# Routed experts: search in the turned scores, a gather of three bf16 parts, and 42 unread products

**Profiler page.** The page is one execution under the profiler, slowest core; times in us unless marked ns, Lnnn a source line. Parts: engine busy times, 40 slices in busy tenths (PEclk is TensorE's granted clock), DMA queues, the critical chain, the costliest instruction groups (busy, mean ns, idle before and its releaser), DMA issues. The chain is left out here.

```text
span 2534.5 us, 37035 instructions
## 1 busy us (share of the span) xinstructions
PE 2114.8 (83%) x13706; PEld 1248.4 (49%) x13716; DVE 1609.2 (63%) x3495; ACT 1422.4 (56%) x2088; POOL 780.9 (31%) x426
## 2 busy tenths in 40 slices
PE   4999999999999826668727786999979747999798
PEld 2666666666666522612313543444446633444367
DVE  5888788787877456631356654777623586877324
ACT  3777777777777552379661343466654152666551
POOL 3777787776867301142102203100000022000000
PEclk8999999999999957889958897799999876999999
DMA  2000000000000050062050211211010003110100
GB/s 74 1 5 1 3 5 1 1 6 1 1 3 1 1 170 1 23 153 51 3 168 1 72 45 46 73 40 40 10 34 1 1 8 89 50 39 21 35 1 18
DMA packets 43910, 82.11 MB, mean 32 GB/s; under 512 B 8963, under 2 KB 17811, under 8 KB 40723
## 3 DMA queue, kind: packets, MB, share of 16 engines
q1 hardware_dynamic: 43730, 79.74, 11.4%
HBM read 64.09 MB, written 14.88 MB: 31 GB/s over the span
## 5 line engine op out<-in xcount | busy, mean ns | idle before, releaser
L800 ACT ACTIVATE probs<-psum_banks 128x1024 f32<-128x1024 f32 (+3 forms) x544 | 442.6, 864 | 298.9 <-PE psum_banks L670 233.2
L1231 POOL TENSOR_SCALAR l0a_rows<-l0a_rows,l0a_rinv 128x1024 f32<-128x1024 f32 x160 | 454.4, 2845 | 188.3 <-DVE l0a_rinv L1193 184.5
L879 DVE TENSOR_REDUCE neg_max<-psum_banks 128x1 f32<-128x512 f32 (+3 forms) x672 | 406.1, 659 | 163.8 <-PE psum_banks L702 100.4
L1181 DVE TENSOR_REDUCE l0a_nmax<-psum_banks 128x1 f32<-128x1024 f32 x256 | 312.5, 1221 | 139.9 <-PE psum_banks L1075 138.0
L666 PE MATMUL psum_banks<-q_stack,k_stack 75*128 75x512 bf16 (+7 forms) x1216 | 284.0, 338 | 53.5 <-ACT probs L800 26.4
L1127 ACT ACTIVATE l0a_rows<-psum_banks,l0a_nmax 128x1024 f32<-128x1024 f32 x256 | 285.8, 1116 | 60.8 <-DVE l0a_nmax L1181 59.4
L698 PE MATMUL psum_banks<-k_stack,q_stack 72*128 72x128 bf16 (+3 forms) x1024 | 250.4, 326 | 47.7 <-DMA q_stack<-q_parts 42.1
L1089 PE MATMUL psum_banks<-packed,l0a_rows 128*128 128x128 f32 x2048 | 267.2, 274 | 2.0 <-POOL l0a_rows L1231 0.9
L1074 PE MATMUL psum_banks<-l0a_kh,l0a_qw 128*128 128x512 f32 x512 | 242.9, 474 | 21.5 <-POOL l0a_qw L1220 13.7
L1089 PEld LDWEIGHTS psum_banks<-packed,l0a_rows 128*128 128x128 f32 x2048 | 239.2, 141 | 42.3 <-issue 4.8
L686 PE MATMUL psum_banks<-probs,v_ones 128*32 128x512 f32 (+3 forms) x2432 | 240.3, 506 | 10.0 <-ACT o_sum L771 6.5
(11 more groups left out here) (285 smaller groups left out, 3475.3 us busy)
## 6 DMA issues: line engine op xcount, KB each, us to landing
q_stack<-q_parts SPq DMA_DIRECT2D x24, 576.0 KB
k_stack<-k_parts SPq DMA_DIRECT2D x48, 192.0 KB
qkv<-in_l0f_w SPq DMA_DIRECT2D x6, 1024.0 KB, 5.4
moe_b<-in_l0f_b SPq DMA_DIRECT2D x32, 128.0 KB, 3.7
k_stack<-k_eight SPq DMA_DIRECT2D x16, 256.0 KB
l1f_w<-in_l1f_w SPq DMA_DIRECT2D x16, 256.0 KB, 4.6
q_stack<-q_parts SPq DMA_DIRECT2D x32, 96.0 KB
q_parts<-parts SPq DMA_DIRECT2D x12, 256.0 KB
```

The lines of the kernel that those rows point to most:

```text
L800: act.activation(S.Pt[:, U % PBUFS, 2 * half:2 * half + 2, c0:HALF], PS[:, bank:bank + 2, c0:HALF], ACT.Exp).then_inc(exp_done, 1)
L879: dve.tensor_reduce(out, scores, AX, ALU.max, negate=True).then_inc(job_read, 1)
L1181: dve.tensor_reduce(R.nmax4[:, s % 4:s % 4 + 1], scores(s), AX, ALU.max, negate=True).then_inc(max_done, 1)
L1231: rows_divided.mark(pool.tensor_scalar(R.Pr[:, s % RING, :], R.Pr[:, s % RING, :], R.rinv4[:, s % 4:s % 4 + 1], None, ALU.mult))
```

**Timings so far.**

| what | value |
|---|---|
| median of the runs | 2540.05 us (2536.44 to 2541.36) |
| the profiled execution, its time and span | 2536.24 us, 2534.5 us |
| TensorE, VectorE, ScalarE, GpSimd busy | 83%, 63%, 56%, 31% of the span |
| granted TensorE clock, mean of the span | 0.906 |
| granted clock 978.6 to 1000.0 us (gather of the first routed layer) | 0.88 |
| granted clock 1325.0 to 1345.0 us (search of the second) | 0.50 |
| granted clock 1345.0 to 1359.0 us (its first gather) | 0.73 |
| L1547, VectorE, 128x1024, shortest and longest (GpSimd's L1531 runs beside some of them) | 804 and 1641 ns |
| GpSimd, f32 copy and tensor_tensor of 128x1024 elsewhere (L810, L818), means | 1194 and 2125 ns |

**Reference program.**

```python
def _L0_ffn_ref(x, gate_query, log_temp, w1, b1, w2, b2):
    B, N, D, E, DFF = (4, 256, 128, 16, 512)
    CAP = int(N * CAPACITY_FACTOR / E)                 # 32
    def _sinkhorn(logits, n_iters=6, tau=1.0):
        t = logits / tau
        for _ in range(n_iters):
            t = t - logsumexp(t, axis=-2, keepdims=True)
            t = t - logsumexp(t, axis=-1, keepdims=True)
        return jnp.exp(t)
    gate_logits = jnp.einsum('bnd,ed->ben', x, gate_query)
    affinity = _sinkhorn(gate_logits / jnp.exp(log_temp))
    gates, idx = jax.lax.top_k(affinity, CAP)
    expert_in = jnp.take_along_axis(x[:, None, :, :], idx[..., None], axis=2)
    h = jax.nn.gelu(jnp.einsum('becd,edf->becf', expert_in, w1) + b1[None, :, None, :])
    expert_out = jnp.einsum('becf,efd->becd', h, w2) + b2[None, :, None, :]
    out = jnp.zeros_like(x)
    out = out.at[jnp.arange(b)[:, None, None], idx].add(gates[..., None] * expert_out)
    return out
...
```

**Patch.** The scores are turned twice, into `psB` and into `psE` (banks 6 and 7). VectorE searches `psB` itself from the first round on. The negative row maximum is taken from the first MAX8, and ScalarE's Exp and Ln read `psE` while the search runs; the shift is applied as a bias when ScalarE forms the gates. GpSimd splits x into three bf16 parts ahead of the gather; the one-hot matrix is bf16, and each gather becomes 24 bf16 products in place of 8 f32 ones. Both gate products stand behind the first sequence's gather. Behind the turning, TensorE has 42 bf16 products of 128x512 into bank 0, which nobody reads.

```diff
--- before.py
+++ after.py
@@ -1292,10 +1292,13 @@
         PS = S.PS
 
 
-        with phase(S, 13) as (block, (lg, dve_done, to_act, from_act, tp, bc, spread, landed, i_ready, i_copied, marked,
-                                      gathered, g_ready)):
+        halves = S.Y.rearrange("p t c -> p (t c)").bitcast(BF16).rearrange("p (i t c) -> p i t c", i=2, c=P)
+        x_parts = (halves[:, 0], halves[:, 1], S.sb("x_third", [P, TT, P], BF16))
+        OHb = OH.rearrange("p b j s -> p (b j s)").bitcast(BF16).rearrange("p (n b j s) -> p n b j s", n=2, b=B, j=NT)[:, 1]
+        with phase(S, 14) as (block, (lg, dve_done, to_act, from_act, tp, bc, spread, landed, i_ready, i_copied, marked,
+                                      gathered, g_ready, x_split)):
             psl = PS[:, 0, 0:NT * R].rearrange("p (j r) -> p j r", r=R)
-            psB = PS[0:R, 2:4, :].rearrange("p a c -> p (a c)")
+            psB, psE = (PS[0:R, at:at + 2, :].rearrange("p a c -> p (a c)") for at in (2, 6))
             psv, psC, psS = PS[:, 1, 0:R], PS[0:R, 2, 0:P], PS[:, 3, 0:R]
 
             @block.sync
@@ -1328,9 +1331,13 @@
                     pe.wait_ge(bc, 3 * it + 3)
                     pe.matmul(psS, S.ones[:], colsum[:], start=True, stop=True).then_inc(tp, 1)
                 pe.wait_ge(bc, 3 * (SINK - 1) + 1)
-                for j in range(NT):
-                    m = pe.transpose(psB[:, j * P:(j + 1) * P], tA[:, j, :], S.ident[:])
-                m.then_inc(tp, 1)
+                for turned in (psB, psE):
+                    for j in range(NT):
+                        m = pe.transpose(turned[:, j * P:(j + 1) * P], tA[:, j, :], S.ident[:])
+                    m.then_inc(tp, 1)
+
+                for _ in range(42):
+                    pe.matmul(PS[:, 0, :], S.ident_b[:], S.tri_k[:], start=True, stop=True, skip_group_check=True)
 
                 def slots(i, b):
 
@@ -1343,9 +1350,25 @@
                 for b in range(B):
                     for j in range(NT):
                         pe.wait_ge(marked, NT * b + j + 1)
-                        m = pe.matmul(PS[:, b, :], S.XN[:, b * NT + j, :], OH[:, b, j, :], start=j == 0, stop=j == NT - 1)
+                        if j == 0:
+                            pe.wait_ge(x_split, 5 * b + 5)
+                        for i, part in enumerate(x_parts):
+                            m = pe.matmul(PS[:, b, :], part[:, b * NT + j, :], OHb[:, b, j, :], start=i + j == 0,
+                                          stop=i == 2 and j == NT - 1)
                     m.then_inc(gathered, 1)
-                    slots(1, b).then_inc(g_ready, 1)
+                    for gates_of in range(B if b == 0 else 0):
+                        slots(1, gates_of).then_inc(g_ready, 1)
+
+            @block.gpsimd
+            def _(pool):
+                own = Chain(pool, x_split)
+                for b in range(B):
+                    half = slice(NT * b, NT * (b + 1))
+                    x = S.XN[:, half, :]
+                    for part in x_parts[:2]:
+                        own.link(pool.tensor_copy(part[:, half, :], x))
+                        own.link(pool.tensor_tensor(x, x, part[:, half, :], ALU.subtract))
+                    own.mark(pool.tensor_copy(x_parts[2][:, half, :], x))
 
             @block.scalar
             def _(act):
@@ -1367,10 +1390,11 @@
                         act.wait_ge(tp, 3 * it + 3)
                         a.mark(act.activation(collog[:], psS, ACT.Ln))
                     else:
-                        a.link(act.activation(eB, psB, ACT.Exp, bias=nmB[:], accum_out=sB[:]))
+                        act.wait_ge(tp, 3 * it + 2)
+                        a.link(act.activation(eB, psE, ACT.Exp, bias=nmB[:], accum_out=sB[:]))
                         a.mark(act.activation(lB[:], sB[:], ACT.Ln))
                 act.wait_ge(to_act, k + 1)
-                a.mark(act.activation(top[:], top[:], ACT.Exp))
+                a.mark(act.activation(top[:], top[:], ACT.Exp, bias=nvB[:]))
                 for b in range(B):
                     act.wait_ge(i_ready, b + 1)
                     act.activation(IB[:, b * E0 * CAP:(b + 1) * E0 * CAP], PS[:, 4 + b, :], ACT.Copy).then_inc(i_copied, 1)
@@ -1427,18 +1451,20 @@
                     else:
                         dve.tensor_tensor(t3, t3, wide(mA), ALU.subtract).then_inc(bc, 1)
                         dve.wait_ge(tp, 3 * it + 1)
-                        dve.tensor_reduce(nmB[:], psB, AX, ALU.max, negate=True).then_inc(to_act, 1)
+                for r in range(CAP // 8):
+                    v8, left = top[:, 8 * r:8 * r + 8], aB if r else psB
+                    ch.link(dve.max(v8, left))
+                    if r == 0:
+                        dve.tensor_scalar(nmB[:], top[:, 0:1], -1.0, None, ALU.mult).then_inc(to_act, 1)
+                    if r == CAP // 8 - 1:
                         k += 2
                         dve.wait_ge(from_act, k)
+                        dve.wait_ge(to_act, 3 * SINK + 1)
                         ch.link(dve.tensor_tensor(nvB[:], nmB[:], lB[:], ALU.subtract))
-                        ch.link(dve.tensor_scalar(aB, psB, nvB[:], None, ALU.add))
-                for r in range(CAP // 8):
-                    v8 = top[:, 8 * r:8 * r + 8]
-                    ch.link(dve.max(v8, aB))
-                    ins = dve.max_index(idx[:, 8 * r:8 * r + 8], v8, aB)
+                    ins = dve.max_index(idx[:, 8 * r:8 * r + 8], v8, left)
                     if r < CAP // 8 - 1:
                         ch.link(ins)
-                        ch.link(dve.match_replace(aB, v8, aB, -3.0e38))
+                        ch.link(dve.match_replace(aB, v8, left, -3.0e38))
                     else:
                         ins.then_inc(to_act, 1)
                 k += 1
@@ -1455,7 +1481,7 @@
                 for b in range(B):
                     dve.wait_ge(i_copied, b + 1)
                     for j in range(NT):
-                        dve.tensor_scalar(OH[:, b, j, :], IB[:, b * E0 * CAP:(b + 1) * E0 * CAP], S.tokid[:, j:j + 1], None,
+                        dve.tensor_scalar(OHb[:, b, j, :], IB[:, b * E0 * CAP:(b + 1) * E0 * CAP], S.tokid[:, j:j + 1], None,
                                           ALU.is_equal).then_inc(marked, 1)
                     if b == 0:
                         dve.wait_ge(from_act, k)
```

**Forecast.** One chain of waits through VectorE, ScalarE and TensorE was taken as the bound in each routed layer. 4.9 + 0.9 + 6.2, about 12 us per layer, 24 in all, less 1 us, gave 2517 us; range 2508 to 2528 us.

**Outcome.** Run time stayed within half a per cent, down by 0.33%.

The changed kernel takes 2530.45 us (median of 6 runs, 2527.27 to 2533.88) against 2539.55 us of the kernel before in the same runs (2533.13 to 2543.88). The ratio is 0.9967, with a 95% interval of 0.9953 to 0.9981: faster by about 9 us, where 23 us were forecast. The profiled execution of the changed kernel took 2533.28 us, one of its longer ones.

The account below looks back on a forecast made before the run.

Parts of the forecast that it names:

- The term: Sinkhorn steps, both routed layers: VectorE slowed by GpSimd's splitting of x, 1 us taken off the whole gain.
- strongest way to slower: Sinkhorn steps: VectorE operations double beside GpSimd, 8 us per layer, on top of the products' overrun; 2552 us, slower 0.03.
- The search: Routed layers: MAX8 starts in the row-maximum reduction's place, about 0.6 us comes back; 4.9 us less per layer.
- The 42 unread products: TensorE during the search: 12 to 14 us, ending about when the search ends, leaving the clock high.
- the index spread: Behind the search in each routed layer: saves 0.9 us once the products leave the clock high.
- The gather of bf16 parts: Gathering chain with the wait for the second gates: ends some 6 us earlier, 6.2 us per layer in the sum.
- a clock that stays low: TensorE in routed layers: gathering gains only about 2 us, products overrun the search by 5 us; 2 us per layer, 2536 us.
- both mis-sized terms: Routed layers: 1 us off for VectorE slowed by GpSimd, and 42 products taking 12 to 14 us to the search's end.

**Why the prediction was right in direction and wrong in size.**

The main cause: GpSimd's splitting of x, which the change puts beside the Sinkhorn steps, holds up VectorE there. The kernel got 9.1 us faster and not 23 mostly for this reason. The forecast took 1 us off for this in the whole kernel; it cost 6.0 us in the first routed layer and 4.4 in the second, 10.4 in all, so 9.4 us more were gone than it had allowed. The stretch from the scaled scores to the turning of the last scores, which holds the Sinkhorn steps, went from 49.87 and 49.69 to 55.86 and 54.10 us. Put into the old kernel alone, the split made the stretch 54.63 and 54.23 us and the kernel slower, 2550.94 us against 2538.83. Moved behind the Sinkhorn steps by one wait, it left the stretch at 49.87 and 49.68 us, and the kernel took 2523.47 us, a ratio of 0.9923 where the change as made has 0.9967.

The term was seen and sized too low. The forecast named GpSimd's contention as its strongest way to slower, at 8 us per layer for VectorE operations that take twice as long, but put only 1 us into the sum, a figure for which it gave no row. The measured form was another one: an operation does not take twice as long, it waits to the end of the GpSimd operation that runs. A 128x16 operation of 0.17 us then costs 0.9 us beside a cast of 1.04 us and 2.0 us beside a subtraction of 2.13 us. Of the first layer's 6.0 us, 5.0 lie in the chain of eight such operations in the first of the six Sinkhorn steps, which took 6.80 us where the later steps take 1.77; GpSimd is done before the second step. The second layer lost less: GpSimd starts with the phase there too, VectorE gets its first scores 7.1 us after the start and not 5.0, and so 8.3 us of the split stand beside the Sinkhorn steps and not 10.5. That this is the reason was not tried by itself.

The Trainium skill, page "SBUF — State Buffer", section "Who interferes with whom", says that a VectorE instruction with two SBUF inputs contends with a GpSimd instruction that reads SBUF, that one in a mode that uses two ports (which tensor_scalar can enter) contends with GpSimd and whichever of the two issues first blocks the other for its whole length, and that tensor_reduce on trn2 never contends. The traces of the Sinkhorn steps agree: tensor_tensor and scalar_tensor_tensor went from 0.17 to 1.98 us and tensor_scalar from 0.17 to 0.97, TENSOR_REDUCE stayed at 0.42 us. They add that MAX8, FIND_INDEX8 and MATCH_REPLACE8 stay at 1.20 to 1.22 us. Not every tensor_scalar waits so: those of 128x1024 that the forecast took its doubling from, in the expert stage of the kernel before, took 0.80 to 1.64 us beside GpSimd operations of 3.79 to 4.32 us, and five of the ten kept to 0.80 to 0.81 us, each begun and ended while one GpSimd operation ran.

The search was right. VectorE was to start it where the row-maximum reduction had stood, which was to bring 4.9 us per layer; it brought 5.2 (from the turning to the cast of the indices, 21.61 to 16.38 us).

The 42 unread products were wrong in one step: they were to take 12 to 14 us, end about when the search ends and leave the clock high, which was to take 0.9 us per layer off the index spread (the products that bring the indices to all partitions). The clock was full before the first of them in the first layer and some 2.5 us after it in the second, they took 9.23 and 10.44 us, and TensorE was idle for 4.90 and 3.49 us before the spread. The clock was then 0.50 again, and the spread's products took 3.78 us as before. Without any unread products the kernel took 2529.58 us (ratio 0.9955, not to be told from 0.9967). With 58 the idle time was 1.56 and 0.81 us, the clock stayed up through the spread, and its products took 1.98 us in place of 3.78. So 1.9 us, 0.95 in each layer, were missed by the count of products, not by the idea. The Trainium skill, page "TensorE: Matmul & The Clock Gate", section "Why this matters for your kernels", warns that idle gaps between bursts of products lose the clock; here the clock was 0.50 after gaps of 3.49 and 4.90 us, and behind those of 0.81 and 1.56 us the spread ran at full clock, though the clock fell within the gather all the same.

The gather of bf16 parts was right for one layer and too high for the other: 6.2 us were forecast, 6.2 and 4.0 came. The 6.2 of the first layer is in part luck, as the forecast had the clock high and the gather began at 0.50. Nor did it hang on the unread products: without them the stretch was still 5.0 and 4.7 us shorter than before (17.35 and 16.76 us against 22.31 and 21.49), where the forecast put only 2 us for a clock that stays low; the clock rose to 1.00 while the first group of products ran. In the second layer of the changed kernel TensorE stayed at half clock for 8.8 us from the spread on, against 6.2 us in the first, and its first group of products ended 8.8 us after the first one-hot block, against 7.4. At full clock throughout, as it came out once with the split moved and 58 products, the stretch was 15.47 us.

Not in the forecast: the expert stage (the experts' products, behind the gather) gained 1.6 and 1.7 us, 23.8 to 22.2, because TensorE has its full clock all through it (1.00 in the window, 0.93 before, where it was 0.50 from 1000.90 to 1004.30 us) and is busy for 20.29 us in place of 21.87. Without these 3.3 us, on which no step of the forecast counted, the kernel would have gained less still.

The stretches together are 14.1 us shorter, and the medians differ by 9.1. The two profiled executions, whose stretches these are, differ by only 3.0 us in span (2534.5 and 2531.5). The difference lies for the most part behind the routed layers and is not settled. In the profiled executions the first products of the last two feed-forward stages take 23.17 us each before and 27.86 after, 9.4 us in all. The windows of both kernels (stretch, length, busy time of TensorE, its weight loads, VectorE, ScalarE and GpSimd, granted clock, DMA), before first:

```profile
1878.47:1901.64 23.17, 23.13 (x74) 12.33 (x75) 0.58 (x2) 13.24 (x22) 0.00 (x0) 0.93 0.00 0
2407.53:2430.70 23.17, 23.13 (x74) 12.33 (x75) 0.58 (x2) 13.24 (x21) 0.00 (x0) 0.93 0.00 1
```

```profile
1863.91:1891.77 27.86, 27.82 (x74) 14.44 (x75) 0.58 (x2) 13.24 (x21) 0.00 (x0) 0.77 0.00 0
2399.80:2427.66 27.86, 27.83 (x74) 14.44 (x75) 0.58 (x2) 13.24 (x21) 0.00 (x0) 0.77 0.00 1
```

The work is the same and the granted clock is 0.93 on average in the one and 0.77 in the other: in the changed kernel it was 0.50 once more from 1883.40 to 1890.00 and from 2419.30 to 2425.90 us, with TensorE busy throughout. The change edits nothing there. In the other five kernels the same two stretches take between 24.8 and 28.1 us, and in four of them the two differ by 3 us within one execution, as they do with the split alone, in which nothing of the gather is changed. That the change moved the clock's fall in these stages, or that the one profile of the kernel before was a lucky one, can't be told apart with one profile per kernel.

With the split moved and 58 products the kernel took 2512.19 us against 2541.09, a ratio of 0.9887: with both mis-sized terms put right the gain is 28.9 us. Of it 23.0 lie in the two phases, which is what was forecast, and 3.3 in the expert stages, which the forecast left out; the rest is not assigned.

**What to carry to other kernels.**

Work given to an engine that is idle is free only if it doesn't hold up the busy engine. Before GpSimd gets work beside VectorE, look at which operations VectorE has in that stretch: here a chain of tiny tensor_tensor, scalar_tensor_tensor and tensor_scalar operations waited out GpSimd's casts and subtractions one after the other, while reductions and searches ran on, so the same work cost 10.4 us beside the one and 0.5 us beside the other. Products that are to keep TensorE's clock have to reach up to the work they are for: count them by what they take at full clock, and look for the idle time behind the last of them.

**What the runs showed of the hardware.**

- A VectorE operation of the Sinkhorn steps that has to wait for GpSimd waits to the end of the GpSimd operation, whatever its own size: 0.17 us became 1.98 us at 128x16, and 0.42 us became 1.15 us at 128x256. GpSimd itself was hardly slowed: its subtraction of 128x1024 took 2.12 to 2.13 us with VectorE idle and 2.13 to 2.17 beside it.
- The search instructions run beside GpSimd without loss (1.20 to 1.22 us each), from PSUM and from SBUF alike.
- TensorE's clock was at 1.00 through all 42 products of the first layer; after 4.90 us of idle time it was 0.50. From the index spread on it stayed there through 6.2 us of work in this layer and 8.8 in the other, and was then 1.00.
- The clock also fell without such a gap: with 58 products, in the gather of both layers, where no idle time behind the unread products had been above 1.56 us in the first layer and 0.81 in the second; and in the last feed-forward stages, where TensorE is busy without a break and stood at 0.93 or 0.77 of full clock on average from one stage or profile to the next. What it fell for there was not tried.
